# A graph network block: per-node degree and its inverse root stored to memory and loaded back in later layers

## The diff under test

Layer 0, which still computes the degree, also stores the copy in `d_stage` to memory (`deg_dram`), and layer 2 stores the inverse root (`dinv_dram`), both by SyncE's queue. Layers 1 and 2 load the degree, layers 3 and 4 the inverse root, by ScalarE's queue, issued two positions before the batch's start. The degree product of layers 1 to 4 is dropped, with ScalarE's copy of it in layer 1, its root in layers 3 and 4, and VectorE's reciprocal in layers 3 and 4. One batch is 128 x 448 values of f32, 229 KB. All of this is for the even path alone.

```diff
--- before.py
+++ after.py
@@ -171,6 +171,8 @@
         least_dram = nc.dram_tensor("least_dram", (1, GROUPS), F32).ap()
         wide_dram = nc.dram_tensor("wide_dram", (1, GROUPS), F32).ap()
         broken_dram = nc.dram_tensor("broken_dram", (1, P), F32).ap()
+        deg_dram = nc.dram_tensor("deg_dram", (BATCHES * P, BATCH), F32).ap()
+        dinv_dram = nc.dram_tensor("dinv_dram", (BATCHES * P, BATCH), F32).ap()
         tables = [table_x, table_a, table_b, table_a, table_b]
         key_flat = key_dram.ap()
         key_rows = key_flat.rearrange("(e o) -> e o", o=1)
@@ -319,6 +321,9 @@
         counts_landed = [sem(f"counts_landed{k}") for k in range(SLOTS)]
         index_in = [sem(f"index_in{k}") for k in range(INDEXES)]
         parts_landed = [sem(f"parts_landed{c}") for c in range(CHUNKS)]
+        deg_stored = [sem(f"deg_stored{k}") for k in range(2)]
+        dinv_stored = [sem(f"dinv_stored{k}") for k in range(2)]
+        degree_in = [sem(f"degree_in{k}") for k in range(2)]
         x_landed = [sem(f"x_landed{k}") for k in range(4)]
         stored = [sem(f"stored{k}") for k in range(2)]
 
@@ -355,6 +360,9 @@
 
             def single(self, layer):
                 return not self.uneven and layer == 0
+
+            def held(self, layer):
+                return before(layer) if self.uneven else BATCHES * min(layer, 1)
 
             def bank(self, layer, k):
                 return 0 if self.single(layer) else k
@@ -405,6 +413,13 @@
             place = {batch: n for n, batch in enumerate(PLANS[layer].order)}
             return [16 * (layer * HALF + max([place[b] // 2 + 1 for b in batches if place[b] % 2 == k] + [0]))
                     for k in range(2)]
+
+        def degree_rows(n, layer):
+            batch = PLANS[layer].order[n]
+            return slice(batch * P, (batch + 1) * P)
+
+        def degree_landed(eng, layer, n, k):
+            eng.wait_ge(degree_in[k], 16 * ((layer - 1) * HALF + n // 2 + 1))
 
         def batches_of(c):
             return range(4 * c, 4 * c + 4)
@@ -569,6 +584,13 @@
             def stores_at(layer, q):
 
                 plan = PLANS[layer]
+                for n, batch in enumerate(plan.order):
+                    if layer == 0 and q - plan.start[batch] == 2:
+                        sp.wait_ge(S["deg_held"], n + 1)
+                        sp.dma_start(deg_dram[degree_rows(n, layer), :], d_stage[:, n % 2, :]).then_inc(deg_stored[n % 2], 16)
+                    if layer == LN1 and q - plan.start[batch] == 3:
+                        sp.wait_ge(S["dinv_ready"], n + 1)
+                        sp.dma_start(dinv_dram[degree_rows(n, layer), :], dinv[:, n % 2, :]).then_inc(dinv_stored[n % 2], 16)
                 for n, batch in enumerate(plan.order):
                     if q - plan.start[batch] == STORE_STEP[layer]:
                         store_of(layer)(n, n % 2, nodes_of(batch), batch == BATCHES - 1)
@@ -745,7 +767,29 @@
                 def hold_degree(n, k, nodes):
                     reach(act, S["deg_ready"], base + n + 1)
                     reach(act, S["own_ready"], base + n - 1)
+                    if not way.uneven:
+                        reach(act, deg_stored[k], 16 * (n // 2))
                     act.copy(d_stage[:, k, :], side[bank[k]][:, 0:BATCH]).then_inc(S["deg_held"], 1)
+
+                def load_degree(n, k, nodes):
+                    if layer < LN2:
+                        reach(act, S["own_ready"], base + n - 1)
+                    else:
+                        reach(act, S["own_ready"], base + min(n, 1) - 1)
+                        reach(act, S["scaled_first"], n - 1)
+                    for other in range(2):
+                        act.wait_ge((deg_stored if layer < GCN1 else dinv_stored)[other], 16 * HALF)
+                    of, to = (deg_dram, d_stage) if layer < GCN1 else (dinv_dram, dinv)
+                    act.dma_start(to[:, k, :], of[degree_rows(n, layer), :]).then_inc(degree_in[k], 16)
+
+                def loaded_root(n, k, nodes):
+                    degree_landed(act, layer, n, k)
+                    act.activation(d_stage[:, k, :], d_stage[:, k, :], ACT.Sqrt,
+                                   bias=shift[:, 0:1]).then_inc(S["deg_held"], 1)
+
+                def square_and_loaded_root(n, k, nodes):
+                    square(n, k, nodes)
+                    loaded_root(n, k, nodes)
 
                 def degree_root(n, k, nodes):
                     reach(act, S["result_ready"], base + n - 1)
@@ -811,6 +855,12 @@
                     act.copy(turned[:, k, :, :].rearrange("p q d -> p (q d)"),
                              side[bank[k]][0:TURN, 0:TURNS * D]).then_inc(S["rows_ready"], 1)
 
+                if not way.uneven and layer:
+                    return {1: {-2: load_degree, 1: relu_and_clear, 2: part_high, 3: part_mid},
+                            LN1: {-2: load_degree, 1: clear_sums, 2: square_and_loaded_root, 3: deviation,
+                                  5: part_high, 6: part_mid},
+                            GCN1: {-2: load_degree, 1: clear_sums, 2: gcn_relu, 3: part_high, 4: part_mid},
+                            LN2: {-2: load_degree, 3: square, 4: deviation, 6: rows}}[layer]
                 return {0: {1: hold_degree, 2: relu_and_clear, 3: part_high, 4: part_mid},
                         1: {1: hold_relu_and_clear, 2: part_high, 3: part_mid},
                         LN1: {1: clear_sums, 2: square_and_root, 3: deviation, 5: part_high, 6: part_mid},
@@ -1201,13 +1251,21 @@
 
                 def own_next(n, k, nodes):
                     reach(dve, S["conv_ready"], base + n + 1)
-                    reach(dve, S["deg_held"], base + n + 1)
+                    if way.uneven or layer == 0:
+                        reach(dve, S["deg_held"], base + n + 1)
+                    else:
+                        degree_landed(dve, layer, n, k)
                     dve.scalar_tensor_tensor(out=sums_own[D:2 * D, nodes], in0=conv[bank[k]][D:2 * D, 0:BATCH],
                                              scalar=0.0, in1=d_stage[D:2 * D, k, :],
                                              op0=ALU.max, op1=ALU.mult).then_inc(S["own_ready"], 1)
 
                 def inverse_root(n, k, nodes):
-                    reach(dve, S["deg_held"], base + n + 1)
+                    if not way.uneven and layer > LN1:
+                        degree_landed(dve, layer, n, k)
+                        return
+                    reach(dve, S["deg_held"], way.held(layer) + n + 1)
+                    if not way.uneven:
+                        reach(dve, dinv_stored[k], 16 * (n // 2))
                     if layer < LN2:
                         reach(dve, S["own_ready"], base + n - 1)
                         reach(dve, S["result_ready"], base + n - 1)
@@ -1223,7 +1281,8 @@
 
                 def norm(n, k):
                     reach(dve, S["var_root"], ln + n + 1)
-                    reach(dve, S["dinv_ready"], sq + n + 1)
+                    if way.uneven or layer == LN1:
+                        reach(dve, S["dinv_ready"], sq + n + 1)
                     if layer == LN2:
                         reach(dve, S["scaled"], sq + n + 1)
                     dve.reciprocal(d_stage[:, k, :], q_stage[:, k, :]).then_inc(S["rstd_ready"], 1)
@@ -1243,7 +1302,8 @@
                 def scale(n, k, nodes):
                     inverse_root(n, k, nodes)
                     reach(dve, S["conv_ready"], base + n + 1)
-                    reach(dve, S["dinv_ready"], sq + n + 1)
+                    if way.uneven:
+                        reach(dve, S["dinv_ready"], sq + n + 1)
                     reach(dve, S["squared"], sq + n - 1)
                     dve.tensor_tensor(r_stage[:, k, :], conv[bank[k]][:, 0:BATCH], dinv[:, k, :],
                                       ALU.mult).then_inc(S["scaled"], 1)
@@ -1568,6 +1629,9 @@
                                          start=False, stop=True)
                     last.then_inc(S["conv_ready"], 1)
 
+                def side_free(n):
+                    reach(pe, S["part_rest"] if layer < LN2 else S["rows_ready"], base + way.freed(layer, n))
+
                 def degree_and_convolve(n, k, nodes):
                     degree(n, k, nodes)
                     convolve(n, k, nodes)
@@ -1576,22 +1640,32 @@
                     reach(pe, S["scaled"], sq + n + 1)
                     pe.matmul(conv[bank[k]][:, 0:BATCH], center, r_stage[D:2 * D, k, :],
                               start=True, stop=True).then_inc(S["centered"], 1)
-                    if layer == LN1:
+                    if layer == LN1 and way.uneven:
                         degree(n, k, nodes)
 
                 def variance(n, k, nodes):
                     reach(pe, S["squared"], sq + n + 1)
-                    reach(pe, S["deg_held"], base + n + 1)
+                    if way.uneven:
+                        reach(pe, S["deg_held"], base + n + 1)
+                    else:
```

(8 more changed lines are left out.)

## The computation

```python
def conv(h, W, b):                                   # layers 0, 1, 2
    m = jnp.concatenate([h[dst], h[src], edge_attr], axis=1) @ W + b
    return jax.ops.segment_sum(m, dst, num_segments=n_nodes)

def _gcn_conv(x, W, b, src, dst, norm, n_nodes):     # layers 3, 4
    h = x @ W
    msgs = h[src] * norm[:, None]
    out = jax.ops.segment_sum(msgs, dst, num_segments=n_nodes)
    return out + b

# layers 0 to 2: h = relu(conv(x)); h = relu(conv(h)); conv(h); then x = layernorm(x + h)
# layers 3, 4, with self loops: deg = segment_sum(ones, dst); dinv = rsqrt(deg); norm = dinv[src] * dinv[dst]
#               h = relu(gcn_conv(x)); gcn_conv(h); then layernorm(x + h)
```

## The kernel as it stood

| | |
|---|---|
| time, median of 3 runs | 4495.88 us (4493.87 to 4497.71) |
| the profiled execution, its own time | 4497.76 us |
| its span in the profile | 4495.9 us |
| TensorE (PE) busy | 4274.9 us, 95% |
| VectorE (DVE) busy | 2355.1 us, 52% |
| ScalarE (ACT) busy | 1321.6 us, 29% |
| GpSimd (POOL) busy | 2766.2 us, 62% |
| DMA | 862.47 MB, mean 192 GB/s |
| chain that ended last | PE 88%, DVE 4%, POOL 2%, issue 2% |

### Profiler output for the unedited kernel

The page is one execution under the profiler, slowest core; times in us unless marked ns, Lnnn a source line. Parts: engine busy times, 40 slices in busy tenths (PEclk is TensorE's granted clock), DMA queues, the critical chain, the costliest instruction groups (busy, mean ns, idle before and its releaser), DMA issues.

```text
span 4495.9 us, 78476 instructions
## 1 busy us (share of the span) xinstructions
PE 4274.9 (95%) x29751; PEld 2110.4 (47%) x29752; DVE 2355.1 (52%) x5218; ACT 1321.6 (29%) x2063; POOL 2766.2 (62%) x2739
## 2 busy tenths in 40 slices
PE   1499999999999999999999999999999999999998
PEld 0244444444444445555544555544555554555554
DVE  5588887887888412222215554543344343444545
ACT  1677777777777400010001111111011010000001
POOL 0376666666665147777747777654777773766674
PEclk9899999999999999999999999999999999999999
DMA  5466666666666677767686666677777768766664
GB/s 57 118 197 190 201 194 199 190 194 199 195 196 190 201 219 199 199 194 199 196 237 190 190 192 191 191 210 199 206 203 207 209 195 237 196 193 189 189 196 128
DMA packets 977482, 862.47 MB, mean 192 GB/s; under 512 B 268932, under 2 KB 921264, under 8 KB 977009
## 3 DMA queue, kind: packets, MB, share of 16 engines
q1 hardware_dynamic: 862480, 728.51, 54.2%
q0 software_dynamic: 74880, 115.33, 11.2%
q10 hardware_dynamic: 39746, 13.52, 1.6%
HBM read 716.86 MB, written 140.26 MB: 191 GB/s over the span
## 4 chain that ended last, share of the span: by engine, by line
PE 88%; DVE 4%; POOL 2%; issue 2%; ACT 1%; DMA 1%; SPq 1%; ACTq 0%; DVEq 0%; POOLq 0%
PE dense_sum L1639 23%; PE pair L1639 16%; PE dense_sum L1670 14%; PE pair L1630 9%; PE pair L1670 9%; PE window L1476 2%; PE window L1482 2%; PE conv L1564 2%; POOL row_parts L650 2%; PE side L1549 1%; PE conv L1567 1%; PE pair L1482 1%; PE pair L1564 1%; PE window L1487 1%; PE pair L1549 1%
## 5 line engine op out<-in xcount | busy, mean ns | idle before, releaser
L1639 PE MATMUL dense_sum<-counts,parts 128*128 128x448 fp8e4 x5880 | 1358.4, 354 | 8.7 <-DMA counts<-matrix 6.1
L650 POOL DMA_INDIRECT row_parts<-table_a,index_held x928 | 968.5, 1044 | 529.1 <-issue 289.4
L650 POOL DMA_INDIRECT row_parts<-table_b,index_held x928 | 963.6, 1038 | 498.9 <-issue 365.2
L873 ACT CAST counts<-pair 128x784 fp8e4<-128x784 f32 x1120 | 892.8, 813 | 311.3 <-PE pair L1630 276.3
L1639 PEld LDWEIGHTS dense_sum<-counts,parts 128*128 128x128 bf16 x5880 | 554.9, 98 | 539.1 <-issue 102.8
L1639 PE MATMUL pair<-counts,parts 128*128 128x448 fp8e4 x3920 | 789.9, 353 | 0.0
L1358 DVE TENSOR_SCALAR work<-iota_x,work 128x392 bf16<-128x392 f16 x2240 | 649.9, 340 | 196.5 <-PE pair L1630 193.5
L1670 PE MATMUL dense_sum<-counts,parts 128*64 128x448 fp8e4 x5880 | 737.4, 361 | 0.0
L1630 PE MATMUL pair<-work 128*128 128x392 bf16 x2240 | 700.7, 337 | 28.5 <-ACT counts L873 12.9
L699 POOL DMA_INDIRECT row_parts<-table_x,index_held x464 | 519.9, 1120 | 127.1 <-issue 124.5
L1639 PEld LDWEIGHTS pair<-counts,parts 128*128 128x128 bf16 x3920 | 363.1, 98 | 405.5 <-issue 90.9
(11 more groups left out here) (205 smaller groups left out, 3025.3 us busy)
## 6 DMA issues: line engine op xcount, KB each, us to landing
counts<-matrix SPq DMA_DIRECT2D x700, 784.0 KB
matrix<-counts SPq DMA_DIRECT2D x140, 784.0 KB, 3.9
row_parts<-table_a,index_held POOLq DMA_INDIRECT x928
row_parts<-table_b,index_held POOLq DMA_INDIRECT x928
edge_in<-in_edge_attr_dram SPq DMA_DIRECT2D x195, 64.0 KB
table_a<-turned_parts SPq DMA_DIRECT2D x56, 168.0 KB
table_b<-turned_parts SPq DMA_DIRECT2D x56, 168.0 KB
row_parts<-table_x,index_held POOLq DMA_INDIRECT x464
```

Source lines behind the costliest of these rows:

```text
L650: pool.indirect_dma_start(out=row_parts[:, k, j, :], out_offset=None, in_=tables[layer], in_offset=bass.IndirectOffsetOnAxis(ap=of_tile(j) ...
L873: act.copy(to[:, :, :, i, :], pair_bank[number % 2][:, :, 0:COLUMNS].rearrange("p i (b c) -> p i b c", c=SPAN), saturate=False).then_inc(S ...
L1639: pe.matmul(dense_of(layer, batch), parts[:, c * CHUNK + i, 0:2 * D], counts_of(slot, i), start=first, stop=False)
```

## Timing with the edit

Faster: a run takes 1.0% less time than it did.

The changed kernel takes 4444.88 us (median of 5 runs, 4440.13 to 4447.90); the kernel before, timed beside it, takes 4493.87 us. The ratio is 0.9895, with a 95% interval of 0.9878 to 0.9912: 47 us of 4496 are gone, between 40 and 55. The forecast was 4420 us, a gain of 76.

The account below looks back on a forecast made before the run. The prediction took TensorE as the limit where the change acts, as long as transfers arrive ahead of it. Its sum was 4496 - 80 - 3 + 8 = 4421 us, given as 4420 us, range 4404 to 4446 us.

Parts of the forecast that it names:

- the only limit: Layers 1 and 3: TensorE busy 710 and 698.7 of 710 us, so what leaves it there leaves the time.
- What TensorE sheds: Layers 1, 3 and 4: 28 degree products each, in line before the convolution at 0.95 us, together 80 us less.
- 3 us at the end: Last batch: the reciprocal of 2.95 us just ahead of the scaling leaves the chain, 3 us less.
- Layer 2: Layer 2: the degree product runs beside the centring product, so its removal should free nothing.
- VectorE and ScalarE: VectorE loses 56 reciprocals, ScalarE copies and roots; TensorE does not wait for them, so worth nothing.
- The give-back: Mostly layer 3: gathered rows and counts come later now and then through added transfers, 8 us added.
- a busy share of 0.75 to 0.81: Layer 3: DMA engines' busy share rises so with the shorter stretch and 9 GB/s of loads.

## Afterwards

### Why the gain was 47 us and not 76

**The main cause.** The forecast took TensorE for the only limit from layer 1 on, and charged late data to denser DMA traffic, 8 us. The main cause of the missing gain is GpSimd's pace in layer 3. The limit next in line was GpSimd, which gathers the rows of the edges outside the dense batches. In layer 3 it issues 464 gathers one after another at about 1.25 us or more, 639 us in all, after a start that waits for layer 2's last stores; TensorE, with 28 products less, caught up with it and waited 25.1 us in that layer, where it had waited 11.1 before. With one gather of eight left out on both sides, GpSimd had room, and the same change gained 76 us (4476.49 to 4400.44) in place of 47 to 49. In layer 3 it gained 23.9 us there in place of 8.6. The reverse shows the same: with the 28 products put back in layer 3, TensorE was busy 22 us more there, and the layer was 4.7 us longer, while the waits for gathered rows shrank from 25.1 to 7.0 us. The kernel took 4444.06 us, by its ratio (0.9904 beside 0.9895) 4 us more than without them, which the intervals do not tell apart. That the 76 us with 7 gathers equal the forecast of 76 is chance: the forecast was 83 less 8 of traffic, and what TensorE shed was worth 75.

**What TensorE sheds: right, a little large.** The forecast was 84 products at 0.95 us in line, 80 us, and 3 us at the end. With GpSimd out of the way the layers 1, 3 and 4 lost 25.0, 23.9 and 26.1 us, where 26.6, 26.6 and 29.6 were forecast: 75 us in place of 83. One reason can be read from the end of the kernel before: in the last batches of layer 4 the centring product and the next batch's degree product start at 4475.62 and 4475.63 us, side by side, and cost nothing extra. In layer 4 five of the 28 degree products run so beside another product of the steps, in layer 3 one: six at 0.95 us are 5.7 of the 8 us. The rest is not traced.

**Layer 2: right.** Its degree products ran beside the centring products, 10 ns apart, so dropping them was forecast to free nothing. Layer 2 went from 741.2 to 740.2 us. The Trainium skill, in "TensorE: Matmul & The Clock Gate", section "Why this matters for your kernels", says that products of few rows which sit in different row groups of the array run at the same time, a few nanoseconds apart. The trace agrees: the centring product takes rows 64 to 127, the degree product rows 0 to 48, and the starts are 10 ns apart.

**VectorE and ScalarE: right.** The forecast gave nothing for what these two engines shed. VectorE was relieved of 163 us and ScalarE of 49, and TensorE's waits for them stayed nearly as they were, but for the end, where the wait of 3.5 us before the last centring product shrank to 0.7 us, and the stretch from the last count product to the end of the span from some 21 to some 18 us.

**The give-back: the step that failed, in cause and in size.** The forecast took 8 us off the gain for data that arrive later in denser traffic. Measured, some 27 to 29 us were lost: 76 us of gain with 7 gathers, 47 to 49 with all, by layers 15 us in layer 3, 7 in layer 1 and 5 in layer 4. Waits for gathered rows grew by 22 us (11.1 to 33.3). Without any added store or load they were still 24.4 and 22.9 us in two profiles, and the kernel took 4432.67 us in one comparison (ratio 0.9871) and 4441.46 us in the other (0.9895), beside 0.9895 and 0.9894 for the changed kernel. So the 38.5 MB cost between nothing and some 11 us, and GpSimd's pace the larger part. The profiles put what traffic cost into layer 1 (699.6 and 698.3 us with the transfers, 693.1 and 693.0 without) and layer 3 (696.4 and 696.7, 691.5 and 692.0), which would be 5 to 7 and about 5 us; how it acts was not tested. The forecast had the DMA engines of layer 3 go from a busy share of 0.75 to 0.81; it was 0.76. The profile before had said it: in layer 3 TensorE idled 11 us for gathered rows while GpSimd was idle for TensorE only 12.8 us of 705. GpSimd's busy share of 62% hid it, because the 0.3 us between two gathers is not counted as busy, and the share runs over layer starts in which GpSimd has to wait. The Trainium skill, in "Perfetto Trace Analysis", section "DMA Instruction — SWDGE (GPSIMD)", says that the profile's end of a transfer instruction of GpSimd is the end of writing its descriptors and not that of the data's movement. The trace agrees: the last gather of one group starts at 3395.69 us and takes 0.94, and TensorE's wait for its rows ends at 3400.25 us, 3.6 us after the gather's end in the profile.

**What the waits drag along.** After 4 of the 19 waits for gathered rows, of 2.5 to 2.8 us, TensorE's granted clock fell for a moment, which made those late gathers dearer than their wait; the forecast had no term for it.

### What to carry to other kernels

When work is taken from the engine that sets the pace, the gain ends where the next chain begins: for each stage, add up the next engine's instructions from start to start, with the gaps between them, and see how long that engine waited for the first one; here GpSimd had waited 12.8 us in layer 3, and the layer gave no more than 8.6. A busy share does not say it, as issue gaps and waits at a stage's start are in it; the waits of both engines for each other do. And a small wait that is there before the change (here 11 us for gathered rows) can be the mark of a chain that runs side by side, and not a cost that stays as it is.

### What the runs showed of the hardware

Late rows can cost more than the wait. In the changed kernel's timeline of TensorE (start us, us, [idle before <- releaser]) a wait of 2.84 us is followed by 14 products that take 2.80 us, and 1.52 us a little later:

```profile
3400.25 0.61 PE L1543 MATMUL window<-onehot,row_parts 128*128 128x128 bf16 x8 [2.84 <-DMA row_parts<-table_a,index_held]
3400.79 2.80 PE L1744 MATMUL dense_sum<-counts,parts 128*64 128x448 fp8e4 x14
...
3406.84 1.52 PE L1744 MATMUL pair<-counts,parts 128*64 128x448 fp8e4 x14
```

The windows of those stretches give the granted clock (the third number from the end), 0.66 and then 1.00:

```profile
3400.00:3405.00 5.00, 4.75 (x35) 2.61 (x36) 0.21 (x1) 0.00 (x0) 3.78 (x5) 0.66 0.18 38
3405.00:3411.00 6.00, 6.00 (x37) 2.87 (x35) 3.70 (x7) 1.23 (x2) 4.78 (x5) 1.00 0.70 200
```

So for a part of those 5 us the engine ran at the lower level of 1.2 GHz, which cost 1.3 us in these 14 products on top of 2.84. It does not follow every such wait. After one of 2.67 us, which ends at 3255.07 us, the same 14 products took 1.51 us at a granted clock of 1.00:

```profile
3255.07 0.61 PE L1543 MATMUL pair<-onehot,row_parts 128*128 128x128 bf16 x8 [2.67 <-DMA row_parts<-table_a,index_held]
3255.60 1.51 PE L1744 MATMUL dense_sum<-counts,parts 128*64 128x448 fp8e4 x14
```

```profile
3255.00:3260.00 5.00, 4.93 (x44) 2.80 (x44) 1.71 (x3) 0.00 (x0) 3.78 (x5) 1.00 0.38 94
```

What decides between the two is not shown. With 7 gathers the granted clock of layer 3 was 1.00 in the mean, in place of 0.99.
